# Mixture of experts after gated attention on one core: all experts for all tokens, or each token's two alone

## The chip, the cores and the metric

One core of a Trainium2 chip runs the whole program. The metric is the device time of one execution in microseconds (us). A core has the matrix engine (PE, its weight loads shown as PEld), the vector engine (DVE), the activation engine (ACT), GpSimd (POOL) and SyncE (SP, which here only issues DMAs). Each works through its own instructions in order; semaphores tie them together. PE writes to eight banks of PSUM, and each bank is 512 fp32 columns wide.

## What is computed

There are 8 batches of 128 tokens with 256 features. The first layer is a gated linear attention with 16 heads; of it this case needs only that its result is x1 = x + attention(x, ctx), one batch after the other. The second layer is

```
xf = layernorm(x1)                                   # 1024 x 256
probs = softmax(xf @ gate_w.T)                       # 8 experts
top_p, top_i = top_k(probs, 2)
out_e = (silu(xf @ fc1[e].T) * (xf @ fc2[e].T)) @ proj[e].T      # width 176 per expert
y = sum over the token's 2 chosen e of top_p * out_e
y += sigmoid(xf @ shared_gate) * ((silu(xf @ s1.T) * (xf @ s2.T)) @ sp.T)   # width 704
out = x1 + y
```

## The kernel before

All eight batches stay in SBUF. Attention goes batch by batch, in two units of 8 heads: SP loads the row maxima (L307, 512 KB, four buffers Z), POOL masks them (L361), ACT exponentiates (L458), PE makes the scores (L928), DVE multiplies (L676), PE makes the outputs (L944). Then come transposes (L954), the heads' norms with a power on POOL (L368), the residual and its statistics (L700 to L702), the second layer norm (L709) and its columns (L962, L494, L717).

The second layer takes groups of two batches (256 tokens). It runs in chunks of 128 features ("slots"): 6 of the shared layer and 11 of all eight experts laid side by side, 17 a group, 68 in all. A chunk is an up part (L1008, twelve matmuls, since columns and weights are each split into a high and a low f16 half and three of the four products are kept), tanh on ACT (L539), features on DVE (L783, L786; for experts L778, L779 and a product on POOL, L388) and a down part (L1027, two fp32 matmuls into bank pD). Every token goes through every expert. The routing sets the weight of the not chosen ones to zero: logits (L971), ranks (L740 to L746), probabilities (L752 to L763), and 11 "spread" matmuls a group (L991) that copy each token's weight to the rows of its expert, evicted by ACT (L523). The split of the weights (L594, L530, L617) runs once, over 17 slots, beside attention.

The order on each engine is written out by hand: for every kind of step a table (PE_AT, ACT_AT, DVE_AT, POOL_AT) gives the tick at which each instance stands in that engine's stream. A tick is a position and no time; one chunk takes four. The first chunk is at tick T0 = 103 and the chunks fill every fourth tick from there:

```
T0 = 103
    return [T0 + 4 * n + offset for n in range(NG * SLOTS)]
```

## Time and profile before

| | |
|---|---|
| median of 3 runs | 259.02 us (258.79 to 259.46) |
| the profiled execution | 259.09 us |
| its span (first to last instruction) | 257.3 us |
| mean granted clock of PE | 0.894 of full speed |
| busy: PE, DVE, ACT, POOL | 228.1, 155.6, 121.5, 115.6 us |

The profile is of one execution. A busy time is the sum in which an engine had an instruction in work; in a group's line the mean of a matmul holds its latency, so that what a matmul costs in a stream is read from the starts of neighbours. "Idle before" is the time for which the engine waited just before the instructions of a group, with what ended it. The granted clock is given as a share of 2.4 GHz.

### The profile page before, as it was taken

Reading aid. Unit: us, or ns where it says so; the run is one execution under the profiler, and the core shown is the slowest. Engines: PE = TensorE matmul, PEld = TensorE weight load, DVE = VectorE, ACT = ScalarE, POOL = GpSimd, SP = SyncE. Lnnn points to the kernel's source line nnn. Section 1 sums busy time; section 2 is a strip of 40 time slices with the busy share of each in tenths; the row PEclk is TensorE's granted clock in tenths of the full one; section 3 lists DMA queues with packets and bytes.
Section 4 is the critical chain, followed back from the end, with each engine's and each line's share of the span. In section 5 each row is a group of like instructions: output and inputs, shape, how many; then the busy total and the mean of one; then the engine's idle time right before and its main releaser. Section 6 shows DMA issues by size and latency. Waiting matters only on the chain.

```text
span 257.3 us, 5047 instructions
## 1 busy us (share of the span) xinstructions
PE 228.1 (89%) x1830; PEld 182.8 (71%) x1830; DVE 155.6 (60%) x407; ACT 121.5 (47%) x331; POOL 115.6 (45%) x150
## 2 busy tenths in 40 slices
PE   2899858481499999999999999999999999999995
PEld 1788746351268688887868788877788888778884
DVE  3849973868786655644793546378466358434332
ACT  1230592966377745434386438257643223451220
POOL 6829790849302734772520478211815741013331
PEclk9995555555569999999999999999999999999999
DMA  6995981340022102002202040001000000100001
GB/s 190 340 348 224 344 329 46 130 162 1 0 84 82 64 21 84 1 3 82 82 3 81 3 124 3 1 3 41 3 0 0 3 3 3 41 0 4 0 0 41
DMA packets 11624, 19.10 MB, mean 74 GB/s; under 512 B 1472, under 2 KB 5056, under 8 KB 11472
## 3 DMA queue, kind: packets, MB, share of 16 engines
q1 hardware_dynamic: 10880, 18.28, 20.6%
q10 hardware_dynamic: 720, 0.51, 0.7%
q8 instruction: 14, 0.23, 0.3%
q14 instruction: 10, 0.08, 0.1%
HBM read 17.67 MB, written 1.11 MB: 73 GB/s over the span
## 4 chain that ended last, share of the span: by engine, by line
PE 77%; DVE 9%; ACT 5%; POOL 2%; issue 2%; DMA 2%; ACTq 1%; DVEq 0%; POOLq 0%
PE pU L1008 32%; PE pD L1027 24%; PE pQ L928 6%; PE pT L886 3%; PE pO L944 3%; DVE Z L676 2%; DMA bias_sb<-bias_g 2%; ACT Z L458 2%; DVE up L617 2%; PE pT L991 1%; POOL hst L368 1%; ACT up L530 1%; PE pU L874 1%; PE pU L871 1%; PE pM L954 1%
## 5 line engine op out<-in xcount | busy, mean ns | idle before, releaser
L1008 PE MATMUL pU<-x2T,up 128*128 128x256 f16 x792 | 98.9, 275 | 0.8 <-DVE h_ff L786 0.7
L1008 PEld LDWEIGHTS pU<-x2T,up 128*128 128x128 f16 x792 | 76.4, 99 | 19.6 <-issue 3.6
L1027 PE MATMUL pD<-w_dn,h_ff 128*128 128x256 f32 (+1 forms) x272 | 71.5, 387 | 0.0
L388 POOL TENSOR_TENSOR h_ff<-p_ff,q_ff 128x256 f32<-128x256 f32 x44 | 32.4, 739 | 77.0 <-DVE p_ff L779 77.0
L539 ACT ACTIVATE s_ff<-pU,unscale 128x256 f32<-128x256 f32 (+1 forms) x68 | 31.9, 471 | 65.8 <-PE pU L1008 65.8
L1027 PEld LDWEIGHTS pD<-w_dn,h_ff 128*128 128x128 f32 (+1 forms) x272 | 46.5, 190 | 7.4 <-issue 2.8
L368 POOL TENSOR_TENSOR hst<-hst,half 128x16 f32<-128x16 f32 x8 | 23.7, 2966 | 39.6 <-DVE hst L695 39.2
L458 ACT ACTIVATE Z<-Z,a_tm 128x128 f32<-128x128 f32 x128 | 39.2, 390 | 0.0
L778 DVE TENSOR_TENSOR q_ff<-pU,w_up 128x256 f32<-128x256 f32 x44 | 18.6, 422 | 33.9 <-ACT s_ff L539 32.2
L928 PE MATMUL pQ<-qk,kT 32*128 32x128 f32 x256 | 24.1, 340 | 5.4 <-DVE Z L676 5.4
L928 PEld LDWEIGHTS pQ<-qk,kT 32*128 32x128 f32 x256 | 20.4, 237 | 9.1 <-DVE Z L676 6.3
L676 DVE SCALAR_TENSOR_TENSOR Z<-pQ,Z 128x512 f32<-128x512 f32 x32 | 20.5, 684 | 3.6 <-PE pQ L928 2.0
L783 DVE SCALAR_TENSOR_TENSOR p_ff<-s_ff,pU 128x256 f32<-128x256 f32 (+1 forms) x24 | 10.0, 416 | 13.9 <-ACT s_ff L539 13.8
L361 POOL TENSOR_SCALAR_AFFINE_SELECT Z<-Z 128x1024 f32<-128x1024 f32 x16 | 17.8, 1123 | 1.1 <-DMA Z<-m_rows 1.1
L779 DVE SCALAR_TENSOR_TENSOR p_ff<-s_ff,pU 128x256 f32<-128x256 f32 x44 | 18.1, 410 | 0.0
L886 PE MATMUL pT<-wqk,qk 128*128 128x32 f32 x64 | 12.8, 367 | 1.6 <-POOL wqk L347 0.8
L886 PEld LDWEIGHTS pT<-wqk,qk 128*128 128x128 f32 x64 | 12.3, 293 | 2.4 <-POOL wqk L347 1.2
L467 ACT ACTIVATE oT<-pO 128x512 f32<-128x512 f32 x8 | 4.8, 597 | 17.9 <-PE pO L944 17.9
L617 DVE SCALAR_TENSOR_TENSOR up<-w_up,wmul,up 128x512 f16<-128x512 f32 (+1 forms) x17 | 12.7, 790 | 0.7 <-ACT up L530 0.7
L944 PE MATMUL pO<-Z,va 128*32 128x128 f32 x256 | 12.5, 323 | 0.4 <-DVE Z L676 0.4
L786 DVE SCALAR_TENSOR_TENSOR h_ff<-p_ff,unscale,pU 128x256 f32<-128x256 f32 (+1 forms) x24 | 11.6, 482 | 0.8
L523 ACT ACTIVATE w_up<-pT,unscale 128x512 f32<-128x512 f32 x12 | 8.2, 686 | 7.6 <-PE pT L991 7.5
(121 smaller groups left out, 236.3 us busy)
## 6 DMA issues: line engine op xcount, KB each, us to landing
Z<-m_rows SPq DMA_DIRECT2D x16, 512.0 KB, 3.8
w_up<-up SPq DMA_DIRECT2D x3, 768.0 KB, 9.3
w_up<-up SPq DMA_DIRECT2D x3, 512.0 KB, 6.4
w_dn<-down SPq DMA_DIRECT2D x1, 1408.0 KB, 11.1
x_sb<-x SPq DMA_DIRECT2D x8, 128.0 KB, 4.0
out<-ctx_sb SPq DMA_DIRECT2D x8, 128.0 KB, 1.8
ctx_sb<-ctx_in SPq DMA_DIRECT2D x6, 128.0 KB, 4.1
w_dn<-down SPq DMA_DIRECT2D x1, 768.0 KB, 8.5
```

The source lines that it names most:

```text
L368: link(pool.tensor_tensor(hst[:, r, 4, :], hst[:, r, 3, :], half[:, :], ALU.pow))
L388: pool.tensor_tensor(h_ff[:, n % 4], p_ff[:, n % 2], q_ff[:, n % 2], ALU.mult).then_inc(he_ok, 1)
L458: last = act.activation(Z[:, n % ZB, i, :], Z[:, n % ZB, i, :], ACT.Exp, bias=a_tm[:, h:h + 1], scale=-1.0)
L539: act.activation(s_ff[f1, n % 2, :], pU[n % 2][f1, 0:TOK], ACT.Tanh, scale=unscale[f1, part(c), 0:1]).then_inc(s_ok, 1)
L676: dve.scalar_tensor_tensor(out=z[:, k], in0=pQ[k][:, :].rearrange("p (c i) -> p c i", c=2), scalar=DH ** -0.5, in1=z[:, k], op0=ALU.mult, ...
L778: dve.tensor_tensor(q_ff[:, n % 2, :], up2, cw[:, f, :], ALU.mult)
L779: dve.scalar_tensor_tensor(out=p, in0=t, scalar=1.0, in1=up1, op0=ALU.add, op1=ALU.mult)\
L886: last = pe.matmul(o, qk[:, b, i, :], wqk[:, i, :], start=(i == 0), stop=(i == 3))
L928: last = pe.matmul(pQ[k][:, i * S:(i + 1) * S], kT[j:j + 32, b, e, c, :], qk[j:j + 32, b, c, :], start=True, stop=True)
L944: last = pe.matmul(pO[32 * g:32 * g + 32, (2 * c + u) * S:(2 * c + u + 1) * S], va[:, b, at:at + 32], Z[:, n % ZB, i, :], start=True, stop ...
L1008: last = pe.matmul(pU[n % 2][:, w * TOK:(w + 1) * TOK], up16[:, c, a, w, kk, :], x2T[:, g % 2, part_x, kk, :], start=(kk == 0 and i == 0), ...
L1027: last = pe.matmul(pD[:, b * E:(b + 1) * E], h_ff[f2, n % 4, b * S:(b + 1) * S], w_dn[f2, c, :], start=(b == 0 and c in (0, NC_SH)), stop= ...
```

## The change

The shared layer stays as it was, 6 chunks a group, 24 in all, at ticks from FF. The experts go out of the chunks. In their place:

- **Rows.** The normalised rows are split into f16 halves before the transposes (high_rows on ACT, low_rows on DVE), and stand in a row of 258 words with the token's target row and its weight. POOL scatters each batch's rows twice, once per chosen expert, into a table `xs` in memory (rows_out, 16 indirect DMAs of 128 rows), with room for 1024 rows per expert. The table is filled with a padding row first, by five DMAs that ACT issues (fill).
- **Places.** A running count per expert, by small matmuls of the selection with a triangle of ones (places on PE), gives each token its row in the table (places on DVE). After the last group `tables` works out, for 23 tiles of 128 rows, the expert and the first row.
- **Tiles.** SP reads a row number into a register and loads the tile (twelve buffers). PE transposes it, multiplies it with its expert's weights, whose address comes from a register (two times three matmuls of 352 columns), transposes the features back and multiplies down. DVE weights the rows, POOL scatters them to `ys` (results_out, 23 indirect DMAs; padding rows are dropped).
- **End.** When all 23 have landed, SP loads the two rows of each token, batch by batch; POOL adds the pair, DVE adds the rest, and SP stores.

The expert weights are laid out by feature (w_ex, wd_ex) and loaded after the first maxima; the spread matmuls, c16, cT and the product on POOL are gone. The ticks of attention are laid closer (scores of batches 0 to 3 stand before tick 98). Cut to its core:

```diff
-NC_EX = NEX * FM // P
-SLOTS = NC_SH + NC_EX
+FE = NEX * FM
+F2 = FM - P
+CAP = B * S
+NT = 2 * CAP // P + NEX - 1
+XW = E + 2
+FILLS = 5
+FILL = CAP * NEX // P + 1
...
+FF = [98, 127, 154, 182]
+X0 = 216
+END = X0 + 4 * NT + 60
...
+def tiles(offset):
+    return [X0 + 4 * j + offset for j in range(NT)]
...
+               rows_out=[115, 139, 160, 209], results=tiles(16), pairs=[326, 334, 334, 340, 344, 348, 353, 361])
...
+             eup=tiles(-1), ht=tiles(6), edn=tiles(10))
...
+            sp.dma_start(w_dn[:, :, :], down).then_inc(in_dn, 16)
+            for i in range(PIECES):
+                sp.dma_start(w_ex[:, i // 2, i % 2, :], up_ex[i]).then_inc(in_up[1][i], 16)
+            sp.dma_start(wd_ex[:, :, :, :], down_ex).then_inc(in_dx, 16)
...
+            for g in range(NG):
+                sp.wait_ge(xs_in[g], 2 * GB * 16)
+            sp.wait_ge(table_ok, 1)
+            sp.wait_ge(C_ok, 2 * NU)
+            for j in range(NT):
+                if j >= XR:
+                    sp.wait_ge(T_full, T_AT["xt", j - XR])
+                    sp.wait_ge(ys_in[(j - XR) % YR], 16 * ((j - XR) // YR + 1))
+                row = sp.value_load(row_of[0:1, j:j + 1], min_val=0, max_val=(FILL - 1) * P)
+                sp.dma_start(xg[:, j % XR, :], xs[bass.ds(row, P), :]).then_inc(xg_in[j % XR], 16)
+            for i in range(YR):
+                sp.wait_ge(ys_in[i], 16 * ((NT - 1 - i) // YR + 1))
+            for b in range(B):
+                sp.dma_start(yt[:, b], ys.rearrange("(c b p) e -> b p c e", c=2, b=B)[b]).then_inc(yt_in[b], 16)
             for b in range(B):
...
+            def rows_out(g):
+                if g == 0:
+                    pool.wait_ge(filled, 16 * FILLS)
+                pool.wait_ge(slot_ok, g + 1)
+                for b in range(GB * g, GB * (g + 1)):
+                    pool.wait_ge(xlo_ok, b + 1)
+                    for c in range(2):
+                        pool.indirect_dma_start(out=xs[:, :], out_offset=bass.IndirectOffsetOnAxis(ap=slot[:, b, c:c + 1], axis=0),
+                                                in_=xrow[:, b % (2 * GB), c, :], in_offset=None).then_inc(xs_in[g], 16)
+            def results_out(j):
+                pool.wait_ge(ey_ok, j + 1)
+                to = xg[:, j % XR, E:E + 1].bitcast(I32)
+                pool.indirect_dma_start(out=ys[:, :], out_offset=bass.IndirectOffsetOnAxis(ap=to, axis=0),
+                                        in_=y_ex[:, j % YR, :], in_offset=None, bounds_check=2 * CAP - 1, oob_is_err=False)\
+                    .then_inc(ys_in[j % YR], 16)
+            def pairs(b):
+                pool.wait_ge(yt_in[b], 16)
+                pool.tensor_tensor(yt[:, b, 0], yt[:, b, 0], yt[:, b, 1], ALU.add).then_inc(pair_ok, 1)
...
+            def high_rows(b):
+                act.wait_ge(x2_ok, b + 1)
+                if b >= 2 * GB:
+                    act.wait_ge(xs_in[b // GB - 2], 2 * GB * 16)
+                    act.wait_ge(*x2_bank(b - 2 * GB)[1:])
+                act.activation(x16[:, b % (2 * GB), :, 0:E], x2[:, b % 2, :].unsqueeze(1).to_broadcast([P, 2, E]), ACT.Copy,
+                               scale=QSCALE).then_inc(xhi_ok, 1)
...
+            def fill(i):
+                lo, hi = FILL * i // FILLS, FILL * (i + 1) // FILLS
+                act.wait_ge(pool_const, 6)
+                act.dma_start(xs[lo * P:hi * P].rearrange("(i p) c -> p i c", p=P),
+                              pad[:, :].unsqueeze(1).to_broadcast([P, hi - lo, XW])).then_inc(filled, 16)
+            def row_columns(j):
+                act.wait_ge(T_full, T_AT["xt", j])
+                if j == 0:
+                    act.wait_ge(wlo_ok, NC_SH + 2 * PIECES)
+                if j >= 2:
+                    act.wait_ge(eup_ok, j - 1)
+                act.activation(xT[:, j % 2], pT[:, :].bitcast(F16)[:, 0:4 * S].rearrange("p (q s) -> p q s", s=S), ACT.Copy)\
+                    .then_inc(xT_ok, 1)
+            def expert_tanh(j):
+                act.wait_ge(eup_ok, j + 1)
+                if j >= 2:
+                    act.wait_ge(he_ok, j - 1)
+                act.activation(s_ex[:, j % 2, :], pQ[j % 2][:, 0:FM], ACT.Tanh, scale=unscale[:, 1, 0:1]).then_inc(se_ok, 1)
+            def feature_columns(j):
+                act.wait_ge(hT_full, j + 1)
+                if j >= 2:
+                    act.wait_ge(M_full, M_AT["edn", j - 2])
+                act.activation(hT[:, j % 2].rearrange("p q s -> p (q s)"), pO[:, 0:2 * S], ACT.Copy).then_inc(hT_ok, 1)
...
+            def low_rows(b):
+                dve.wait_ge(xhi_ok, b + 1)
+                r = b % (2 * GB)
+                dve.scalar_tensor_tensor(out=x16[:, r, :, E:2 * E], in0=x2[:, b % 2, :].unsqueeze(1).to_broadcast([P, 2, E]),
+                                         scalar=QSCALE, in1=x16[:, r, :, 0:E], op0=ALU.mult, op1=ALU.subtract)\
+                    .then_inc(xlo_ok, 1)
...
+                link(dve.tensor_reduce(rank[:, r, 0], gt, AX.X, ALU.add))
+                b0 = GB * g
+                dve.tensor_scalar(sel16[:, b0:b0 + GB, :], rank[:, r, 0], 2.0, None, ALU.is_lt).then_inc(sel_ok, 1)
+                if g < NG - 1:
+                    dve.wait_ge(sel_ok, g + 1)
+                    if g == 0:
+                        dve.wait_ge(in_late, 80)
+                    sum_in = cum16[:, g - 1, :] if g else cst16[:, 3 * P:3 * P + NEX]
+                    link(dve.tensor_tensor(cum16[:, NG - 1, :], sel16[:, b0, :], sel16[:, b0 + 1, :], ALU.add))
+                    dve.tensor_tensor(cum16[:, g, :], sum_in, cum16[:, NG - 1, :], ALU.add).then_inc(cum_ok, 1)
+                    dve.wait_ge(cum_ok, g + 1)
...
+            def places(g):
+                r = g % 2
+                b0, q0 = GB * g, 2 * r
+                at, top, mine = place[:, r, 0], place[:, r, 1], place[:, r, 2]
+                dve.wait_ge(M_full, M_AT["places", g])
+                dve.tensor_tensor(at, pM[:, 0:GB * NEX].rearrange("p (b e) -> p b e", e=NEX), sel16[:, b0:b0 + GB, :],
+                                  ALU.mult).then_inc(place_read, 1)
+                dve.wait_ge(place_read, g + 1)
+                dve.tensor_reduce(ends[:, r, 0], at, AX.X, ALU.add)
+                link(dve.tensor_reduce(ends[:, r, 1], at, AX.X, ALU.max))
+                dve.tensor_tensor(top, at, bc(ends[:, r, 1], NEX), ALU.is_equal)
+                dve.tensor_copy(slot[:, b0:b0 + GB, 1], ends[:, r, 1])
+                link(dve.tensor_tensor(slot[:, b0:b0 + GB, 0], ends[:, r, 0], ends[:, r, 1], ALU.subtract))
+                link(dve.tensor_tensor(mine, top, place[:, r, 3], ALU.mult))
+                link(dve.tensor_tensor(top, place[:, r, 3], mine, ALU.subtract))
                 if g >= 2:
-                    dve.wait_ge(M_full, M_AT["route_cols", g - 2])
-                link(dve.tensor_copy(c16[:, r, :, 0, :], rank[:, r, 0]))
-                dve.tensor_tensor(c16[:, r, :, 1, :], rank[:, r, 0], c16[:, r, :, 0, :], ALU.subtract).then_inc(c16_ok, 1)
+                    dve.wait_ge(xs_in[g - 2], 2 * GB * 16)
+                dve.tensor_copy(xrow[:, q0:q0 + GB, :, E].bitcast(I32),
+                                tok[:, b0:b0 + GB, :])
+                weight = xrow[:, q0:q0 + GB, :, E + 1]
+                dve.tensor_reduce(weight[:, :, 1], mine, AX.X, ALU.add)
+                dve.tensor_reduce(weight[:, :, 0], top, AX.X, ALU.add).then_inc(slot_ok, 1)
...
+            def tables():
+                at = GB * NEX
+                dve.wait_ge(M_full, M_AT["places", NG - 1])
+                dve.tensor_tensor(owns[:, 0], pM[:, at:at + NEX].unsqueeze(2).to_broadcast([P, NEX, NEX]), over,
+                                  ALU.is_gt).then_inc(place_read, 1)
+                dve.wait_ge(place_read, NG + 1)
+                link(dve.tensor_reduce(held[:, 0], owns[:, 0], AX.X, ALU.add))
+                link(dve.tensor_tensor(owns[:, 1], held[:, 0].unsqueeze(1).to_broadcast([P, NEX, NEX]), low, ALU.mult))
...
+                dve.tensor_scalar(row_of[:, :], line[:, 1], float((FILL - 1) * P), None, ALU.min).then_inc(table_ok, 1)
...
+            def expert_features(j):
+                t, p = s_ex[:, j % 2, :], p_ex[:, j % 2, :]
+                dve.wait_ge(se_ok, j + 1)
+                link(dve.scalar_tensor_tensor(out=p, in0=t, scalar=1.0, in1=pQ[j % 2][:, 0:FM], op0=ALU.add, op1=ALU.mult))
+                if j >= 2:
+                    dve.wait_ge(hT_full, j - 1)
+                dve.scalar_tensor_tensor(out=h_ex[:, j % 2, :], in0=p, scalar=unscale[:, 1, 1:2], in1=pQ[j % 2][:, FM:2 * FM],
+                                         op0=ALU.mult, op1=ALU.mult).then_inc(he_ok, 1)
+            def expert_out(j):
+                dve.wait_ge(M_full, M_AT["edn", j])
+                if j >= YR:
+                    dve.wait_ge(ys_in[j % YR], 16 * (j // YR))
+                dve.tensor_scalar(y_ex[:, j % YR, :], pM[:, 0:E], xg[:, j % XR, E + 1:E + 2], None,
+                                  ALU.mult).then_inc(ey_ok, 1)
+            def final_out(b):
+                dve.wait_ge(pair_ok, b + 1)
+                dve.wait_ge(y_ok, b + 1)
+                dve.tensor_tensor(o_sb[:, b, :], y_sb[:, b, :], yt[:, b, 0], ALU.add).then_inc(o_ok, 1)
...
+            def row_columns(j):
+                free(T_BEFORE, ("xt", j))
+                pe.wait_ge(xg_in[j % XR], 16 * (j // XR + 1))
+                for q in range(4):
+                    last = pe.transpose(pT[:, :].bitcast(F16)[:, q * S:(q + 1) * S], xg[:, j % XR, :].bitcast(F16)[:, q * P:(q + 1) * P], id16)
+                last.then_inc(T_full, 1)
+            experts = {}
+            def expert_up(j):
+                if j == 0:
+                    pe.wait_ge(wlo_ok, NC_SH + 2 * PIECES)
+                    pe.wait_ge(C_ok, 2 * NU)
+                    pe.wait_ge(table_ok, 1)
+                experts[j] = pe.value_load(expert_of[0:1, j:j + 1], min_val=0, max_val=NEX - 1)
+                pe.wait_ge(xT_ok, j + 1)
+                if j >= 2:
+                    pe.wait_ge(he_ok, j - 1)
+                for kk in range(2):
+                    for i, (a, part_x) in enumerate(((0, 0), (1, 0), (0, 1))):
+                        w = ex16[:, a, kk].rearrange("p w (e f) -> p w e f", f=FM)[:, :, bass.ds(experts[j], 1), :]
+                        last = pe.matmul(pQ[j % 2][:, 0:2 * FM], xT[:, j % 2, 2 * part_x + kk, :],
+                                         w.rearrange("p w e f -> p w (e f)"), start=(kk == 0 and i == 0), stop=(kk == 1 and i == 2))
+                last.then_inc(eup_ok, 1)
+            def feature_columns(j):
+                pe.wait_ge(he_ok, j + 1)
+                if j == 0:
+                    pe.wait_ge(oT_ok, B)
+                else:
+                    pe.wait_ge(hT_ok, j)
+                pe.transpose(pO[:, 0:S], h_ex[:, j % 2, 0:P], id32)
+                pe.transpose(pO[0:F2, S:2 * S], h_ex[:, j % 2, P:FM], id32).then_inc(hT_full, 1)
+            def expert_down(j):
+                free(M_BEFORE, ("edn", j))
+                if j == 0:
+                    pe.wait_ge(in_dx, 16)
+                pe.wait_ge(hT_ok, j + 1)
+                w = [wd_ex[0:n, bass.ds(experts[j], 1), i, :].rearrange("p e f -> p (e f)") for i, n in enumerate((P, F2))]
+                pe.matmul(pM[:, 0:E], hT[:, j % 2, 0, :], w[0], start=True, stop=False)
+                pe.matmul(pM[:, 0:E], hT[0:F2, j % 2, 1, :], w[1], start=False, stop=True).then_inc(M_full, 1)
```

## Rows read from the trace of the kernel before

**Rows 1.** The page: busy time, share of the span, instructions.
```profile
PE 228.1 (89%) x1830; PEld 182.8 (71%) x1830; DVE 155.6 (60%) x407; ACT 121.5 (47%) x331; POOL 115.6 (45%) x150
```
**Rows 2.** The page: granted clock in tenths and GB/s, in 40 slices.
```profile
PEclk9995555555569999999999999999999999999999
...
GB/s 190 340 348 224 344 329 46 130 162 1 0 84 82 64 21 84 1 3 82 82 3 81 3 124 3 1 3 41 3 0 0 3 3 3 41 0 4 0 0 41
```
**Rows 3.** Stretches: window, its length, busy by engine, clock, DMA share, GB/s.
```profile
30.00:60.00 30.00, 20.42 (x159) 15.85 (x159) 20.84 (x48) 23.11 (x65) 18.15 (x20) 0.50 0.47 172
60.00:75.00 15.00, 6.90 (x57) 5.06 (x58) 11.79 (x22) 7.68 (x19) 6.52 (x7) 0.51 0.10 36
75.00:90.00 15.00, 14.31 (x140) 10.70 (x138) 10.00 (x33) 11.39 (x35) 6.49 (x7) 1.00 0.18 61
90.00:105.00 15.00, 15.00 (x129) 12.12 (x126) 7.78 (x21) 8.06 (x25) 6.74 (x7) 1.00 0.12 47
```
**Rows 4.** Timeline of PE, 57 to 98 us: start, duration, what.
```profile
57.05 2.08 PE L928 MATMUL pQ<-qk,kT 32*128 32x128 f32 x16
...
72.05 4.10 PE L1008 MATMUL pU<-x2T,up 128*128 128x256 f16 x24
...
90.41 1.16 PE L928 MATMUL pQ<-qk,kT 32*128 32x128 f32 x16
...
92.47 1.47 PE L1008 MATMUL pU<-x2T,up 128*128 128x256 f16 x12
93.78 1.03 PE L1027 MATMUL pD<-w_dn,h_ff 128*128 128x256 f32 x4
94.64 1.47 PE L1008 MATMUL pU<-x2T,up 128*128 128x256 f16 x12
...
97.32 0.65 PE L944 MATMUL pO<-Z,va 128*32 128x128 f32 x16
```
**Rows 5.** Timeline of all engines, 250 us to the end.
```profile
250.61 3.62 PE L1027 MATMUL pD<-w_dn,h_ff 128*128 128x256 f32 x16
...
254.71 0.81 SPq L318 DMA_DIRECT2D out<-ctx_sb  x2
```
**Rows 6.** The page: the chain that ended last, by engine.
```profile
PE 77%; DVE 9%; ACT 5%; POOL 2%; issue 2%; DMA 2%; ACTq 1%; DVEq 0%; POOLq 0%
```
**Rows 7.** Groups of DVE: shapes, count, busy us, mean ns, idle before.
```profile
L676 DVE SCALAR_TENSOR_TENSOR Z<-pQ,Z 128x512 f32<-128x512 f32 x32 | 20.5, 684 | 3.6 <-PE pQ L928 2.0 <-ACT Z L458 1.5
L617 DVE SCALAR_TENSOR_TENSOR up<-w_up,wmul,up 128x512 f16<-128x512 f32 (+1 forms) x17 | 12.7, 790 | 0.7 <-ACT up L530 0.7
L786 DVE SCALAR_TENSOR_TENSOR h_ff<-p_ff,unscale,pU 128x256 f32<-128x256 f32 (+1 forms) x24 | 11.6, 482 | 0.8
L783 DVE SCALAR_TENSOR_TENSOR p_ff<-s_ff,pU 128x256 f32<-128x256 f32 (+1 forms) x24 | 10.0, 416 | 13.9 <-ACT s_ff L539 13.8
L700 DVE TENSOR_TENSOR x_sb<-x_sb,ht 128x256 f32<-128x256 f32 x8 | 6.1, 766 | 5.0 <-POOL ht L373 5.0
L740 DVE TENSOR_TENSOR cmpt<-lg 128x64 f32<-128x64 f32 x8 | 2.2, 272 | 0.1
L762 DVE CAST c<-rank 128x16 f16<-128x16 f32 x4 | 0.7, 175 | 0.1
```
**Rows 8.** The page's DMA issues: count, KB each, median us to landing.
```profile
Z<-m_rows SPq DMA_DIRECT2D x16, 512.0 KB, 3.8
...
x_sb<-x SPq DMA_DIRECT2D x8, 128.0 KB, 4.0
out<-ctx_sb SPq DMA_DIRECT2D x8, 128.0 KB, 1.8
```
**Rows 9.** Groups of POOL.
```profile
L368 POOL TENSOR_TENSOR hst<-hst,half 128x16 f32<-128x16 f32 x8 | 23.7, 2966 | 39.6 <-DVE hst L695 39.2
L361 POOL TENSOR_SCALAR_AFFINE_SELECT Z<-Z 128x1024 f32<-128x1024 f32 x16 | 17.8, 1123 | 1.1 <-DMA Z<-m_rows 1.1
L354 POOL TENSOR_TENSOR va<-ctx_sb,vmean 128x256 f32<-128x256 f32 x8 | 5.0, 621 | 0.7
```
**Rows 10.** Groups of ACT.
```profile
L458 ACT ACTIVATE Z<-Z,a_tm 128x128 f32<-128x128 f32 x128 | 39.2, 390 | 0.0
```
**Rows 11.** Groups of PE's weight loads, the up matmuls.
```profile
L1008 PEld LDWEIGHTS pU<-x2T,up 128*128 128x128 f16 x792 | 76.4, 99 | 19.6 <-issue 3.6 <-DVE h_ff L786 0.8
```

More of the change, by code:

```diff
@@ L72 @@
[L72 to L76 removed]
+    return [FF[n // NC_SH] + 4 * (n % NC_SH) + offset for n in range(NG * NC_SH)]
+def tiles(offset):
+    return [X0 + 4 * j + offset for j in range(NT)]
@@ L570, in _ @@
                     high_weights(c)
+                for i in due(t, ACT_AT["fill"]):
+                    fill(i)
         @block.vector
```

478 lines of the change are left out of this document (250 added, 228 removed).

## The prediction

> **What bounds the kernel now.** I read the page's busy shares first, then the slices with the granted clock, then the stretches, then the chain, then single lines. The busy shares put PE at 89% and DVE, the next, at 60% [rows 1]. The slices show that this is two kernels in a row. From 30 to 75 us the granted clock is 0.50 of full speed, 1.2 GHz, and PE is busy 20.42 of 30 and then 6.90 of 15 us; from 75 us on the clock is 1.00, 2.4 GHz, and PE is busy in all but fractions of each stretch [rows 2, 3]. The first up matmuls stand at 72.05 us [rows 4], the last down ones end at 254.2 [rows 5]. So: 72 us of attention start, in which nothing is full, then 182 us in which PE is the bound and every other engine waits for it; the chain says the same, PE 77%, DVE 9% [rows 6]. A chunk's price is read from starts, not from the means (these hold latency): twelve up matmuls start at 92.47 and the down ones at 93.78, 1.31 us or 0.109 each of 256 columns; the next chunk's start at 94.64, 0.86 for two fp32 down matmuls [rows 4]. A chunk costs 2.17 us; 68 of them, 148 us, and the rest of the 182 is attention and routing.
>
> **What the change takes off PE.** 44 expert chunks x 2.17 = 95.5 us; 44 spread matmuls of 256 columns at the same 0.109, 4.8; small transposes, 1. Sum 101. It adds 23 tiles. One has six f16 matmuls of 352 columns (0.109 x 352/256 = 0.15 each, 0.90), two fp32 down matmuls (0.86), four f16 and two fp32 transposes of 128 columns (some 0.10 each, 0.60, scaled from the 0.109 with the weight load for floor): 2.4 us, and 23 are 54. The number 23 is fixed: 2,048 chosen rows fill 16 tiles, eight experts' remainders up to 7 more, and all 23 always run, so no luck in the routing helps. Net PE work falls by 46 us. If PE stayed the bound all through, the answer would be 257.3 - 46 = 211. It does not stay so, because experts now start only when the last token is routed, and their results come home through memory.
>
> **Stage 1, to the first shared chunk.** The weights that must be split by then fall from 17 slots to some 8, 9 x 0.79 us less on DVE [rows 7] and the same on ACT; one more batch of attention is put in their place (8 us of PE at the low clock, where sixteen score matmuls take 2.08 us against 1.16 at the full one [rows 4]). The table of 65 x 128 rows of 1,032 bytes that ACT's queue clears is 8.6 MB, which at the 340 GB/s of the full slices [rows 2] is 25 us of all queues, beside maxima loads of 3.8 us [rows 8] that can grow to twice that. Four buffers stand before these. Bounds: 6 us gained, 8 lost. I take none: 72 us.
>
> **Stage 2, to the last batch's normalised columns.** Beside it lie 18 shared chunks, the scores of batches 4 to 7, the norms and x2 from 2 or 3 on, and three groups of routing. PE: 18 x 2.17 = 39; 8 score steps x 1.1, 9 output steps x 0.6 [rows 4], transposes and logits some 7: 61 us. DVE: 8 score steps of 1.28 (20.5 / 16), 10 [rows 7]; per batch 0.77 for the residual and some 2.8 for the others of 256 columns at 0.42 each, six batches, 21; expert weight splits, eight of 704 columns at about 0.9, 7; 18 features of two instructions (0.416 + 0.482), 16; shared outputs 2. Routing grows: a group had 18 instructions, and with the selection, the running counts and the places it has some 30, between 0.175 and 0.272 each [rows 7], 6.3 us with the hand-overs; three groups 19. Sum 75 us, with chained waits near 80. POOL: 6 batches x (2 x 1.12 + 2.97 + 2.3) [rows 9] = 45, less the early masks, plus 12 scatters. ACT: 35 of attention (4.9 a batch in decays alone [rows 10]), 8 tanh, 7 splits, 3 exponentials: 53. So **DVE takes PE's place**, 80 against 61, in the middle. Bounds: 61 (PE bound) and 95 (75 over 0.79, DVE's share in its fullest stretch after 30 us, 11.79 of 15 [rows 3]). I take 80: last columns at 152 us.
>
> **Stage 3, last columns to first tile.** This is a chain: logits and three DVE instructions 1.2; ranks and selection 2.6; places on PE 0.6; route part 2 and places on DVE 3.2; four indirect scatters on POOL; landing; SP reads a row number and issues, 0.5; landing; transposes and copy 1.2. No row shows an indirect DMA. Its issue on POOL lies between 0.62 us (POOL's lightest 128x256 row) and 2.97 (its dearest, 16 powers a row) [rows 9]; 128 row addresses are nearest in size to the mask's one pass, 1.12, so I take 1.2, four are 5. Landings lie between 1.8 (stores) and 4.0 (loads of 128 KB) [rows 8]; I take 2 and 3. Sum 20 us, against 13 of PE work (six chunks) to cover it: 7 us of PE idle. First tile at 172.
>
> **Stage 4, tiles.** ACT per tile: 0.6 + 0.35 + 0.4; DVE 0.35 + 0.4 + 0.42; POOL 1.2; PE 2.4. PE bounds, and the transposes of a tile are asked for 3.2 us after its up matmuls, more than tanh and features need (1.5). The register work (a loaded number and eight weight addresses a tile) shows in no row: at least nothing, if PE's sequencer runs ahead; at most what SP takes for an issue (0.81 for two [rows 5]) for each of nine, 3.6 us a tile, which alone would be above 2.4. Nearer to nothing, since the idle of PE's weight loads put down to issue is 3.6 us over 792 [rows 11]. 22 x 2.4 = 53: last tile starts at 225.
>
> **Stage 5, the way home.** Before: last matmul to the end 3 us [rows 5]. After, from the last tile's start: up 0.9, tanh and features 1.5, transposes and copy 0.9, down 1.1, weighting 0.5, scatter 1.2 + 2; only then eight loads of 256 KB, issued at 0.4 each and landing over 8 us (2.1 MB at 340 GB/s is 6, plus 2 of latency); last pair 0.8, sum 0.5, store 2.3. Sum 20: 245. The Trainium skill ("DMA: Bandwidth & Descriptors", Anatomy of one DMA) gives a POOL-issued DMA some 2.0 us fixed, issue and landing together; by it each scatter costs 2.3 in place of my 1.2 + 2, and the sum would be 245 in place of 247. No row here shows one.
>
> **The sum.** 72 + 80 + 20 + 53 + 20 = 245 us of span; the profiled run was 259.09 with a span of 257.3, so 1.8 more: **247 us**, against 259.09 there and a median of 259.02, the same within 0.1. That is 4.7% less. A measurement of this kernel can tell some 0.3%, 0.8 us, from no change.
>
> **The rivals.**
> (a) PE stays the bound in stage 2 (61 for 80): the tasks are listed so that DVE's routing fills its idle 40%. For it: DVE was busy only 60% of the span before [rows 1]. Against it: 75 us of DVE work can't be packed into 61. A mixture, with stage 1 at 68, gives 231. Chance 0.20.
> (b) Slower: POOL's indirect DMA becomes the pace. Its place: one per tile, 23 of them, and the four in stage 3. At x us each, 22 tiles cost x - 2.4 more and the five exposed ones x - 1.2, so it decides from x = 2.4 and ends slower than before from x = 2.6. At the upper bound of 2.97 it is 12.5 + 8.9 more: 268. For it: POOL's rows are slow and in order. Against it: 23 intervals of 2.4 us with nothing else on POOL. Register work on PE past 2.9 us a tile would look the same. Chance 0.15 together.
> (c) Slower: the granted clock stays at 0.50 in stage 2 (or in part of the tiles). For it: between 30 and 60 us PE was busy 68% of the time and stood at 0.50 [rows 3], and stage 2 has PE at 61 of 80, 76%. Against it: at half clock the same work takes some 105 us and PE is full again, which is what it was when the clock rose near 75. Half of stage 2 at 1.2 GHz costs 20 us: 267. The Trainium skill ("TensorE: Matmul & The Clock Gate", Part 1) says that half rate is the default and activity lifts it, and warns of idle gaps; by it stages 2 and 3 are where the clock is at risk, and the trace agrees so far that full clock came with dense up matmuls. Chance 0.13.
> (d) Near parity or otherwise: stage 2 at 95 us, the loads of stage 1 colliding: 255 to 262. Chance 0.10.
> Forecast as summed: 0.42, its own range 238 to 255.
> That the change doesn't do what it says is excluded by the fixed count of tiles.
>
> Faster 0.42 + 0.20 + 0.04 = 0.66; same 0.05; slower 0.29. The range takes in most of (a) and of (b) and (c): 229 to 271.
>
> **What would show it.** Right: first shared chunk near 72; DVE above 80% busy between 75 and 150 with PE under 85%; a PE gap of some 7 us before the first register-addressed matmul near 172; tiles every 2.4 us with PE full at clock 1.00; 15 us with PE idle at the end. Wrong: tile pace above 2.7 with POOL or PE's queue as releaser; clock 0.50 past 80 us; POOL's scatter rows above 2 us.

## The result and the profile after

The changed kernel takes 263.09 us (median of 4 runs, 262.75 to 264.11) against 259.24 for the kernel before on the same chip (4 runs): a ratio of 1.0156, 95% interval 1.0123 to 1.019. I forecast 247.0, 4.7% faster; it is 1.6% slower. A ratio leaves out the executions that fell in a second, slower state of the chip, in which the profiles of two later runs were taken (wide_pieces at 262.11 us, wide_from_sp at 260.15). The profile after is of the longest of the four executions, 264.11 us. Its page, where it answers [rows 1, 2, 6] (busy; granted clock and GB/s in 40 slices; chain):

```profile
span 262.1 us, 4799 instructions
PE 197.1 (75%) x1473; PEld 144.8 (55%) x1473; DVE 158.8 (61%) x444; ACT 122.1 (47%) x333; POOL 130.0 (50%) x155
PEclk9999999999999777999799999999999999999555
GB/s 206 304 161 359 419 401 119 325 286 348 270 358 187 80 4 80 163 80 81 3 81 4 0 3 52 30 83 85 120 139 62 104 86 78 62 40 22 4 276 204
PE 55%; DVE 17%; issue 8%; ACT 8%; DMA 7%; SPq 2%; POOL 1%; ACTq 0%; DVEq 0%; POOLq 0%
```

PE lost 31 us of its busy time and has 55% of the chain where it had 77%; DVE, ACT, DMAs and idle time put down to issue share the rest. PE's timeline has the marks of my five stages (first shared up, last batch's columns, first tile's up, last tile's up and down):

```profile
82.38 2.64 PE L1187 MATMUL pU<-x2T,up 128*128 128x256 f16 x12
...
161.12 0.38 PE L1141 MATMUL pM<-cst,xrow 128*128 128x128 f16 x4
...
182.14 1.07 PE L1228 MATMUL pQ<-ex,w_ex 128*128 x6 [0.42 <-issue]
...
236.21 1.06 PE L1228 MATMUL pQ<-ex,w_ex 128*128 x6
...
241.74 1.17 PE L1249 MATMUL pM<-wd_ex,w_ex 128*128 x2 [0.67 <-ACT w_ex L635]
242.84 1.22 PE L1250 MATMUL pM<-wd_ex,w_ex 48*128 x2
```

| stage | forecast | measured | off |
|---|---|---|---|
| 1, to the first shared up | 72 | 82.4 | +10.4 |
| 2, to the last batch's columns (161.5) | 80 | 79.1 | -0.9 |
| 3, to the first tile's up | 20 | 20.6 | +0.6 |
| 4, to the last tile's up | 53 | 54.1 | +1.1 |
| 5, to the end | 20 | 25.9 | +5.9 |
| span | 245 | 262.1 | +17.1 |

Three middle stages came out within 1.1 us each; the first and the last missed. For stage 1, ACT's timeline from 43 us shows why (ACTq is its queue of DMA issues, "<-issue" idle time that nothing in the profile released):

```profile
43.91 0.45 ACTq L610 DMA_DIRECT2D xs<-pad  x1
...
48.53 0.40 ACTq L610 DMA_DIRECT2D xs<-pad  x1
...
48.97 6.35 ACTq L610 DMA_DIRECT2D xs<-pad  x1
...
55.36 0.25 ACT L535 ACTIVATE eM<-pM 128x96 f32<-128x96 f32 x1 [3.82 <-issue]
...
57.81 4.67 ACTq L610 DMA_DIRECT2D xs<-pad  x1
...
62.53 0.31 ACT L571 ACTIVATE hst<-hst,tiny 128x16 f32<-128x16 f32 x1 [4.20 <-issue]
```

Two of the five fill DMAs take 6.35 and 4.67 us to issue where the others take 0.4, and ACT's next instruction waits behind each, 3.82 and 4.20 us. The stretches after, where they answer [rows 3], and the DMA issues, where they answer [rows 8]:

```profile
30.00:60.00 30.00, 20.27 (x169) 16.05 (x168) 16.05 (x33) 17.14 (x51) 10.77 (x11) 1.00 0.90 297
60.00:75.00 15.00, 7.91 (x73) 6.01 (x74) 8.49 (x14) 7.68 (x24) 7.42 (x7) 1.00 1.09 317
75.00:90.00 15.00, 8.25 (x77) 5.81 (x78) 10.69 (x25) 12.49 (x28) 7.38 (x6) 0.94 0.61 202
90.00:105.00 15.00, 11.60 (x94) 8.38 (x93) 14.00 (x44) 9.39 (x30) 9.06 (x8) 0.72 0.10 37
```
```profile
xs<-pad ACTq DMA_DIRECT2D x5, 1677.0 KB, 15.9
Z<-m_rows SPq DMA_DIRECT2D x16, 512.0 KB, 4.6
kT<-xs SPq DMA_DIRECT2D x23, 129.0 KB, 2.1
...
Z<-ys SPq DMA_DIRECT2D x8, 256.0 KB, 5.0
```

The DMA share goes from 0.47 and 0.10 in the first two stretches to 0.90 and 1.09, and the maxima loads from 3.8 to 4.6 us. So two causes offer themselves: the pieces of the fill hold ACT at its own issues (theory A), or the bytes of the fill slow the loads (theory B).

### The profile page after: what moved, and what is told of

Read it like the earlier page. It is cut to its first block, busy times and chain, and to the rows that moved or that the text cites. A ratio compares the mean times of both kernels' runs of the same rounds, so it can differ in the third digit from the quotient of the medians.

```text
span 262.1 us, 4799 instructions
## 1 busy us (share of the span) xinstructions
PE 197.1 (75%) x1473; PEld 144.8 (55%) x1473; DVE 158.8 (61%) x444; ACT 122.1 (47%) x333; POOL 130.0 (50%) x155
## 4 chain that ended last, share of the span: by engine, by line
PE 55%; DVE 17%; issue 8%; ACT 8%; DMA 7%; SPq 2%; POOL 1%; ACTq 0%; DVEq 0%; POOLq 0%
PE pQ L1228 8%; PE pM L1250 6%; PE pU L1187 6%; PE pD L1201 5%; PE pT L1063 5%; PE pQ L1105 5%; DVE Z L786 4%; PE pM L1249 4%; ACT Z L544 4%; PE pO L1121 3%; DVE ex L729 3%; PE pO L1239 2%; DMA Z<-ys 2%; PE pT L1210 2%; DMA x_sb<-x 1%
## 5 line engine op out<-in xcount | busy, mean ns | idle before, releaser
L461 POOL DMA_INDIRECT ys<-w_ex,kT x23 | 22.6, 983 | 49.6 <-DVE w_ex L964 49.6
L1187 PE MATMUL pU<-x2T,up 128*128 128x256 f16 x264 | 37.1, 295 | 5.6 <-DVE w_up L937 5.6
L1187 PEld LDWEIGHTS pU<-x2T,up 128*128 128x128 f16 x264 | 26.8, 105 | 13.2 <-DVE w_up L937 6.3
L786 DVE SCALAR_TENSOR_TENSOR Z<-pQ,Z 128x512 f32<-128x512 f32 x32 | 20.6, 685 | 13.2 <-ACT Z L544 8.8
L1201 PE MATMUL pD<-w_dn,w_up 128*128 128x256 f32 (+1 forms) x96 | 25.6, 392 | 1.2 <-DVE x_sb L945 1.2
L1228 PE MATMUL pQ<-ex,w_ex 128*128 x138 | 24.4, 313 | 0.8 <-issue 0.8
L454 POOL DMA_INDIRECT xs<-xrow,slot x16 | 16.1, 1009 | 10.1 <-DVE xrow L901 6.1
L646 ACT ACTIVATE w_up<-pU,unscale 128x256 f32<-128x256 f32 (+1 forms) x24 | 11.2, 466 | 19.0 <-PE pU L1187 18.7
L1121 PEld LDWEIGHTS pO<-Z,va 128*32 128x32 f32 x256 | 7.8, 134 | 20.9 <-DVE Z L786 19.3
L1201 PEld LDWEIGHTS pD<-w_dn,w_up 128*128 128x128 f32 (+1 forms) x96 | 16.4, 189 | 4.4 <-DVE x_sb L945 1.3
L1250 PE MATMUL pM<-wd_ex,w_ex 48*128 x46 | 16.5, 440 | 0.0
L620 ACT ACTIVATE w_ex<-pT 128x512 f16<-128x512 f16 x23 | 13.6, 592 | 4.2 <-PE pT L1210 4.2
L1249 PE MATMUL pM<-wd_ex,w_ex 128*128 x46 | 14.4, 395 | 1.3 <-ACT w_ex L635 1.3
## 6 DMA issues: line engine op xcount, KB each, us to landing
xs<-pad ACTq DMA_DIRECT2D x5, 1677.0 KB, 15.9
```

The costliest lines, as they stand in the source:

```text
L461: pool.indirect_dma_start(out=ys[:, :], out_offset=bass.IndirectOffsetOnAxis(ap=to, axis=0), in_=y_ex[:, j % YR, :], in_offset=None, bound ...
L786: dve.scalar_tensor_tensor(out=z[:, k], in0=pQ[k][:, :].rearrange("p (c i) -> p c i", c=2), scalar=DH ** -0.5, in1=z[:, k], op0=ALU.mult, ...
L1121: last = pe.matmul(pO[32 * g:32 * g + 32, (2 * c + u) * S:(2 * c + u + 1) * S], va[:, b, at:at + 32], Z[:, n % ZB, i, :], start=True, stop ...
L1187: last = pe.matmul(pU[n % 2][:, w * TOK:(w + 1) * TOK], up16[:, c, a, w, kk, :], x2T[:, g % 2, part_x, kk, :], start=(kk == 0 and i == 0), ...
L1201: last = pe.matmul(pD[:, b * E:(b + 1) * E], h_ff[f2, n % 4, b * S:(b + 1) * S], w_dn[f2, c, :], start=(b == 0 and c == 0), stop=(c == NC_ ...
L1228: last = pe.matmul(pQ[j % 2][:, 0:2 * FM], xT[:, j % 2, 2 * part_x + kk, :], w.rearrange("p w e f -> p w (e f)"), start=(kk == 0 and i == ...
```

## The experiments

Each ratio is to the kernel before on the same chip, with its 95% interval; the changed kernel's is 1.0156. Stage marks are from each run's profile; those of profiles of kernels with the same first part differ by up to 4 us (first up at 74.96 to 78.74 in five that issue the old fill from SP), so only larger steps count, and ratios decide. Part of that scatter has a visible sign, told in the last section: in the profiles after, small_fill, wide_pieces, wide_from_sp, more_vector and paired_rows the matmuls of the first 30 us are slower than in the others.

### The fill: its queue, its pieces, its bytes

**small_fill**, only the tiles that stay partly empty on these inputs:

```
-  xs[lo * P:hi * P] <- pad, in FILLS DMAs
+  for e in range(2 * i, 2 * i + 2): xs[(8 * e + 1) * P:(8 * e + 3) * P] <- pad;  i == 4: the last tile
```

> The fill of the expert table is cut to the tiles that stay partly empty for these inputs (tiles 1 and 2 of each expert and the last: 17 of 65, so 26 per cent of the bytes and 26 per cent of the 1032-byte pieces); the routed rows and the output are as before. Theory A, ACT is held at its own DMA issues because the fill's many pieces fill its queue: no issue on ACT over 1 us, first shared chunk's up at 73 to 76 us instead of 82.4, time 254 to 256. Theory B, the fill's bytes slow the Z loads and with them the attention: the same numbers here, but the Z loads back at a median under 4.0 us. Theory C, the late stage 1 comes from the order of the work or from the clock: first up still at 80 to 83, time 261 to 264.

**few_bytes**, the same and 48 x 128 pieces of 8 bytes to an idle table:

```
+  act.dma_start(idle_rows[12 * i * P:12 * (i + 1) * P, E:XW] ..., pad[:, E:XW] to [P, 12, 2])
```

> The same cut fill, and beside it 48 tiles of 128 pieces of only 8 bytes each to an idle table, so that ACT's queue gets as many pieces as in the changed kernel but 27 per cent of the bytes. Theory A (pieces in ACT's queue): again issues of several us on ACT, first up at 80 to 83 us, time 261 to 264. Theory B (bytes): as small_fill, first up at 73 to 76, 254 to 256. If the small pieces drain so fast that the queue never fills, A gives issues of 1 to 3 us and 256 to 259.

**wide_pieces**, the fill from 13 pad rows side by side:

```
-  xs[lo * P:hi * P].rearrange("(i p) c -> p i c") <- pad to [P, hi - lo, XW]
+  xs[lo * P:hi * P].rearrange("(p i) c -> p (i c)") <- wide        # [P, 13 * XW], in wd_ex's space
```

> All 8.6 MB are filled, from a block of 13 pad rows built in the space of the down weights, so in pieces of 13.4 KB: 640 pieces in place of 8320; the down weights are loaded behind it. Theory A: no issue on ACT over 1 us, first up at 73 to 77, time 254 to 257 though all bytes are there. Theory B: first up at 80 to 83, time 261 to 264, Z loads as slow as after the change (median 4.6, longest 9.1).

**fill_from_sp**, the old pieces from SP:

```
+  maxima_in(n);  if 4 <= n < 9: sp.dma_start(<fill n - 4>)
```

> The same five fill DMAs issued by SP between the Z loads 4 to 8, in place of ACT. Theory A: ACT no longer stops, but SP does in its place, for about the same 11 us over two issues, and the Z loads behind them are late: first up between 76 and 84, time 255 to 264, and the stall shows as an SP issue of 4 to 7 us. Theory B: no change from the changed kernel, first up 80 to 83, time 261 to 264, Z loads as before.

| run | ratio | ACT idle at issue | first up | first tile | span |
|---|---|---|---|---|---|
| small_fill | 1.0034 (0.9992 to 1.0076) | none | 78.4 | 178.4 | 257.6 |
| few_bytes | 1.0144 (1.0084 to 1.0205) | 6.66 and 2.37 | 80.0 | 180.0 | 260.2 |
| wide_pieces | 0.9988 (0.9954 to 1.0022) | none | 78.2 | 180.3 | 260.0 |
| fill_from_sp | 0.9975 (0.9932 to 1.0018) | none | 76.2 | 177.8 | 257.2 |

Theory A holds. ACT's queue in few_bytes, where all that was added to small_fill is 6,144 pieces of 8 bytes:

```profile
45.80 3.36 ACTq L613 DMA_DIRECT2D xs<-pad  x1
...
49.19 0.49 ACTq L618 DMA_DIRECT2D idle_rows<-pad  x1
49.73 4.42 ACTq L613 DMA_DIRECT2D xs<-pad  x2
...
54.81 0.25 ACT L536 ACTIVATE eM<-pM 128x96 f32<-128x96 f32 x1 [6.66 <-issue]
```

The number of pieces ahead in the queue holds ACT, nearly whatever they carry: with 27% of the bytes the time is back at the changed kernel's, and without the pieces (small_fill), or with few of them and all bytes (wide_pieces), the stop is gone. wide_pieces also moves the load of the down weights (2,048 KB) behind the fill; fill_from_sp leaves it in place and gains as much, so that move is not needed for the result. The Trainium skill ("DMA: Bandwidth & Descriptors", Issuing engines are not separate DMA queues) says that issuing from more engines saves only "the time on the sequencer it takes to initiate the DMA, which is usually small relative to the DMA itself"; here that time was 6.35 and 4.67 us against 15.9 to landing, on an engine that is in every batch's chain, and it decided. SP is held in the same way, as theory A had it. In fill_from_sp its fills take 0.47 to 1.28 us to issue, but the maxima load behind a fill then takes up to 6.79, where no maxima issue took over 0.47 in the changed kernel:

```profile
51.31 1.01 SPq L369 DMA_DIRECT2D xs<-pad  x1
53.31 5.95 SPq L354 DMA_DIRECT2D Z<-m_rows  x1
59.30 1.14 SPq L369 DMA_DIRECT2D xs<-pad  x1
60.49 6.79 SPq L354 DMA_DIRECT2D Z<-m_rows  x1
```

It costs little there, since SP mostly waits for free buffers anyway (72.4 us ahead of its maxima loads in the changed kernel); still POOL stands 7.2 us for two late loads, where it stood for none. So the stop follows the queue, and what changed is who can afford it. But my size was wrong by half: the three that free ACT bring 1.2 to 1.8% (3 to 4.7 us), not 8. The profiles of like kind say the same: first up at 78.4 and 78.2 (small_fill, wide_pieces) against 82.4, and at 76.2 (fill_from_sp) against 80.0 (few_bytes). With no stop it stands at 76 to 78 us, not at 72.

### What bounds the way to the first tile

The first four runs stand on fill_from_sp, the others on wide_from_sp (at the end of the next part). **more_vector** and **more_tensor** add work to each of the 24 shared chunks, **fixed_expert** prices the register addressing:

```
+  more_vector:  DVE's product (t + 1) * up1 is made twice
+  more_tensor:  three matmuls into pU[n % 2][:, 0:TOK], written over by the next
-  fixed_expert: experts[j] = pe.value_load(expert_of[0:1, j:j + 1])
+                experts[j] = j // 3
```

> On the kernel with the fill issued from SP (fill_from_sp, 257.7 us; first up at 76.2, first tile's up at 177.8, so 101.5 us between): in every one of the 24 shared chunks DVE does its first feature product twice (0.41 us and a link each, 10 to 11 us in all). Theory D, DVE is the bound of the stretch to the first tile, as the forecast took it: the stretch grows by 9 to 11 us, time 266 to 269. Theory P, PE is still the bound there: it grows by at most 3, time 258 to 261. Theory O, no engine bounds it and the written order's chains do: both this run and more_tensor grow by a part, 4 to 8 us each.

> On the same kernel: PE does three more 128x256 fp16 matmuls in every shared chunk (24 x 3 x 0.12 = 8.8 us at the full clock) that write what the next ones write over. Theory D: the stretch grows by at most 3 us, time 258 to 261. Theory P: it grows by 8 to 10, time 265 to 268. Theory O: a part, 3 to 7 us.

> On the same kernel: the up and down matmuls of tile j take expert j // 3, a constant, in place of the number in a register; the load of the register on PE is left out too, so most rows meet the wrong expert's weights. If the registers cost what PEld's idle time marked as issue suggests (two gaps of 0.33 us in each tile of 2.54), the pace falls to 2.0 to 2.3 us and the time by 6 to 12, to 246 to 252. If the gaps are only where the weight load waits for the matmuls ahead of it (PE itself shows no idle), the pace stays 2.5 and the time 256 to 258.

more_vector: 1.0263 (1.0171 to 1.0354), 265.25 us; first tile at 182.9. more_tensor: 1.0197 (1.0126 to 1.0268), 263.53 us; first tile at 181.3. Against 0.9975 that is 7.4 us (by the intervals 5 to 10) for 10.1 us of DVE work and 5.7 (4 to 8) for some 8.8 of PE work: each engine's added work is paid by about two thirds. The ratio alone does not quite exclude full payment by DVE, but the stages do. Stage 2 takes 84.5 us in more_vector where it takes 80.2 in paired_rows, a profile of like kind, 4.3 for 18 of the 24 added products (some 7.6 us), and stage 3 takes 20.9 where it took 20.6. In more_tensor the two stages take 83.3 and 22.2 where fill_from_sp's take 80.6 and 20.9. So neither engine bounds the whole stretch: theory O, by these two. The stretches of fill_from_sp say how both can be:

```profile
76.00:106.00 30.00, 20.88 (x186) 15.51 (x187) 24.01 (x65) 22.90 (x63) 18.53 (x19) 0.77 0.55 139
106.00:136.00 30.00, 26.35 (x258) 20.07 (x258) 23.86 (x72) 18.80 (x60) 18.21 (x18) 0.89 0.20 68
136.00:166.00 30.00, 27.58 (x238) 21.32 (x236) 25.99 (x99) 11.98 (x37) 15.35 (x16) 0.94 0.06 19
```

DVE leads by 24 to 21 in the first 30 us, PE by 26 to 24 and 28 to 26 after.

fixed_expert: 0.9976 (0.994 to 1.0013), no change; tiles 2.54 us apart as before. From 185 to 230 us its weight loads show the same idle time marked issue that I had suspected (6.0 and 6.0 us in fill_from_sp too), so that is no cost of registers:

```profile
L1255 PEld LDWEIGHTS pM<-wd_ex,w_ex 48*128 48x128 f32 x36 | 5.3, 184 | 6.0 <-issue 6.0
L1244 PEld LDWEIGHTS pO<-cst,w_ex 128*128 128x128 f32 x18 | 2.5, 138 | 6.0 <-issue 6.0
```

**roots_on_act** and **plain_multiply** (on wide_from_sp) shorten the chain of each batch (POOL's power of -0.5 over 16 heads):

```
-  pool.tensor_tensor(hst[:, r, 4, :], hst[:, r, 3, :], half, ALU.pow)
+  roots_on_act:   act: Ln, then Exp with scale -0.5
+  plain_multiply: pool ... ALU.mult
```

> On the kernel with the fill issued from SP: the head norms' power of -0.5 (POOL, 128x16, 3.0 us mean, 8 times) becomes a logarithm and an exponential on ACT (about 0.25 us each by its 128x16 rows), so each batch's chain from attention to routed rows is some 2.4 us shorter while ACT gets 4 us more and no other engine's work changes but POOL's. Theory O, the chains between the engines set the stretch to the first tile: first up 2 to 4 us sooner, first tile's up 4 to 8 us sooner, time 250 to 255. Theory D or P, an engine's work sets it: the gain is under 1.5 us, time 256.5 to 259.

> On wide_from_sp: the head norms' power on POOL becomes a multiplication (3.0 us to about 0.2, 8 times), nothing goes to ACT, so the rows are not normed rightly and the routing differs. Theory O, chains between the engines: the first tile's up 4 to 9 us sooner, time 247 to 252. Theory D or P, engine work: under 1.5 us of gain. It is the clean form of roots_on_act, where ACT's ten table loads of 1.28 us came in.

roots_on_act (on fill_from_sp): 1.0458 (1.0413 to 1.0503), 271.33 us, the slowest of all. ACT's groups show what I had not priced:

```profile
L587 ACT ACT_TABLE_LOAD x5 | 6.4, 1283 | 0.1
L588 ACT ACT_TABLE_LOAD x5 | 6.4, 1283 | 0.1
```

From the fourth batch on, once tanh is in use, each logarithm and the exponential behind it load a table, ten loads and 12.8 us on ACT in all. The Trainium skill ("ScalarE: Activation LUTs", Table sets: the hidden batching unit) puts a logarithm and an exponential into one set, one load for both; the trace agrees only for the three batches ahead of the first tanh, where the pair needs none of its own. The Trainium skill ("ScalarE: Activation LUTs", What ACT_TABLE_LOAD costs) gives 1,283 ns for a load, and the trace agrees with that. plain_multiply is the clean test: 0.9883 (0.9847 to 0.9919) against 0.9852 (0.9797 to 0.9907) of its base wide_from_sp, no gain for 8 x 2.7 us less on POOL (the kernel leaves out the power, so its rows are not normed; the rest of its work is the same). The head norm's chain is not what bounds the stretch, and theory O in that form falls.

**filler_early** and **filler_late** put idle fp32 matmuls where PE stands at half rate:

```
+  if t in range(45, 98, 2):   # late: range(84, 111, 2)
+      pe.matmul(pD[:, 0:2 * P], id32, cst[:, 0:2 * P])
```

> On wide_from_sp: 27 more 128x256 fp32 matmuls on PE, one in every second step of the written order from the first scores to the first shared up, into the bank of the shared down (0.8 us each at half the clock, 0.4 at full). Theory K, the half-rate clock to 97 us costs part of stages 1 and 2: the clock rises before 76 us, the first ups take 1.47 us in place of 2.7, and the time falls by 2 to 5 in spite of the added work. Otherwise the added work delays the scores and the time rises by 2 to 8.

> As filler_early, but 14 matmuls in the steps 84 to 110, about 62 to 100 us, where PE is 65 to 75 per cent busy at the half rate. Theory K: the rate doubles by 85 us in place of 97, three ups save 1.25 us each and the time falls by 1 to 4. Otherwise it rises by 1 to 5.

0.9869 (0.9809 to 0.993) and 0.9921 (0.9886 to 0.9956), no gain either. In filler_early the rate did rise for a while, from 1.2 to 2.4 GHz by the durations: PE was busy all of 60 to 70 us, the score groups from 68.3 us on and the first up run at the full rate, and after PE stood idle 3.49 us for ACT it is lost again:

```profile
72.43 1.16 PE L1115 MATMUL pQ<-qk,kT 32*128 32x128 f32 x16 [2.11 <-DVE Z L795]
...
77.65 1.47 PE L1197 MATMUL pU<-x2T,up 128*128 128x256 f16 x12
...
84.98 2.08 PE L1115 MATMUL pQ<-qk,kT 32*128 32x128 f32 x16
86.99 2.74 PE L1197 MATMUL pU<-x2T,up 128*128 128x256 f16 x12
```

The up is no earlier for it (77.7): PE waits for DVE ahead of the scores there, and its rate is covered. Only one of the first three ups was lifted in each of these profiles, so what the full rate all through would be worth is not shown; what is shown is that 27 added matmuls cost nothing there that the ratio can tell.

**split_later** moves DVE's and ACT's eight splits of the experts' weights out of the first 30 us, and **split_later_max_early** DVE's four maxima ahead as well:

```
-  whi=[..., 93, 94, 95, 95, 95, 98, 104, 106],           wlo=[..., 94, 96, 98, 100, 102, 104, 106, 108]
+  whi=[..., 110, 116, 122, 128, 134, 140, 148, 156],     wlo=[..., 112, 118, 124, 130, 136, 142, 150, 158]
-  wmax=[20, 22, 24, 26, 73, 73, 82, 86]
+  wmax=[20, 22, 24, 26, 53, 54, 56, 60]                  # the second run
```

> On wide_from_sp (255.6): the eight splits of the experts' up weights (0.87 us each on ACT, 0.86 to 1.2 on DVE) go from the steps 93 to 108, where DVE is busy 24 to 26 of 30 us and makes nearly the whole chain, to the steps 110 to 158. Theory E, the stretch is bound by DVE for its first 30 us and by PE (27 of 30) after: the first 30 us lose 7 us of DVE work and the time falls by 3 to 6, to 249.5 to 252.5; from 106 us on PE is as busy as before. Theory O, chains between engines without a bound: under 1.5 us either way, 254 to 257. If the splits are now in the way where DVE is busy 26 of 30 us (136 to 166), the gain is given back there: 254 to 258 with a first third that is shorter.

> As split_later, and DVE's four maxima over the same weights (1.6 us each) go from the steps 73 to 86 to 53 to 60, about 40 to 50 us, where DVE is idle 4 of 10 us. Theory E: the first up comes 1 to 3 us sooner and the time is 0 to 3 below split_later. If they delay the first score products: the first up is 0 to 3 us later and the time 0 to 3 above it.

0.9917 (0.9887 to 0.9947) and 1.0032 (0.9993 to 1.007): the one at or a little above its base (0.9852, the intervals overlap), the other clearly above it. split_later's stretches, and then fill_from_sp's over the second one:

```profile
76.00:106.00 30.00, 26.41 (x244) 19.68 (x245) 23.36 (x69) 23.19 (x68) 23.20 (x22) 0.74 0.53 172
106.00:151.00 45.00, 35.79 (x336) 27.36 (x333) 38.01 (x121) 26.19 (x79) 24.11 (x22) 0.89 0.08 27
```
```profile
106.00:151.00 45.00, 40.18 (x384) 30.51 (x383) 36.99 (x121) 25.48 (x81) 26.51 (x25) 0.89 0.14 46
```

The first 30 us got what theory E said: PE does 26.4 us of work there in place of 20.9 while DVE's splits are away. From 106 to 151 it is the other way round, PE 35.8 in place of 40.2 with DVE at 38 of 45: the gain is given back. In fill_from_sp DVE is busy 80 to 87% of each third from 76 to 166, and work moved from one place of it only moved the wait. The run with the maxima early is 1.2% slower than split_later. Its first up stands at 78.0 in place of 76.2, which is within the scatter of the profiles, so that the maxima delay the first score products is a guess.

### The way home, and the tiles

**paired_rows** (a token's two rows side by side), **pairs_on_dve** (the pair sums on DVE) and **nineteen_tiles**, all on fill_from_sp:

```
+  paired_rows:    token index 2 * t + c;  yt[:, b] <- ys.rearrange("(b p c) e -> b p c e")[b]
+  pairs_on_dve:   dve.tensor_tensor(yt[:, b, 0], yt[:, b, 0], yt[:, b, 1], ALU.add), POOL's left out
+  nineteen_tiles: NT = 2 * CAP // P + NEX - 5
```

> On the same kernel: the result table holds a token's two rows side by side (row 2 t + c in place of t + 1024 c), so that the loads at the end move pieces of 2 KB in place of 1 KB. If the eight loads (2.1 MB, the last back about 8.7 us after the first is issued) are bound by the number of pieces, the end comes 1.5 to 4 us sooner: 253.5 to 256. If they are bound by the bytes or by their issue, or if the scatters get slower by it, no change: 257 to 258.5.

> On the same kernel: the sums of a token's two rows at the end go from POOL (8 x 0.74 us, in line with DVE's 8 x 0.68) to DVE, which then does two additions for each batch. If the two engines slow each other and the hop between them costs, each addition falls to 0.41 us and the end comes 1 to 2 us sooner: 255.5 to 257. If the loads' arrival sets it, no change: 257 to 258.5.

> On the same kernel: 19 tiles in place of 23; on these inputs the experts hold 239 to 285 rows and need 19, so the last four tiles compute on pad rows alone and are left out (on other inputs rows would be missing). If the tiles are bound by PE at 2.54 us each and nothing else ends with them, the time falls by 10.2 us, to 247 to 248.5. If the results' scatters or the loads behind them set the end, it falls by less than 8.

paired_rows: 1.0003 (0.9966 to 1.004), no gain. pairs_on_dve: 0.9945 (0.9916 to 0.9975), 0.8 us under fill_from_sp by the ratios, in which the intervals overlap. The groups at the end, first after, then with the sums on DVE:

```profile
256.32 2.27 POOL L468 TENSOR_TENSOR Z<-Z 128x256 f32<-128x256 f32 x3 [0.52 <-DMA Z<-ys]
257.07 2.14 DVE L970 TENSOR_TENSOR ctx_sb<-x_sb,Z 128x256 f32<-128x256 f32 x3 [0.66 <-POOL Z L468]
```
```profile
249.88 0.42 DVE L973 TENSOR_TENSOR Z<-Z 128x256 f32<-128x256 f32 x1
250.34 0.42 DVE L974 TENSOR_TENSOR ctx_sb<-x_sb,Z 128x256 f32<-128x256 f32 x1
```

Beside POOL an addition of DVE took 0.71 us (2.14 / 3), alone 0.42. nineteen_tiles, a single execution: 244.92 us, 12.8 under fill_from_sp's median for four tiles less. From the first tile's up to the end its profile has 68.2 us against 79.4, 11.2 for the four where PE's pace makes 10.2; its first tile also stands 2.9 us earlier, which is within the scatter of the marks. On these inputs the last four tiles compute on pad rows alone.

**all_mended**, and **wide_from_sp**, which has both fill edits and the pair sums on DVE:

> The fill issued from SP, the roots on ACT and the pair sums on DVE together. By theory O the gains add: 257.7 less 4 to 7 less 1 to 2 gives 249 to 253, below both kernels. By theory D or P 255 to 257.5.

> The two fill edits together, and the pair sums on DVE: SP issues the five fills between the Z loads, from the 13-row block, 640 pieces of 13.4 KB. In wide_pieces one such fill landed in 10.0 us where the 1032-byte pieces took 15.9, and in pairs_on_dve (257.3) the queues are full from 40 to 86 us. If the piece size is what keeps the Z loads late there, the first up comes 1 to 3 us sooner and the time is 254 to 256.5. If the later half of the stretch sets its end, 256.5 to 258.

all_mended carries the ten table loads: 1.042 (1.0393 to 1.0448), 269.64 us. wide_from_sp is faster than the kernel before and than the changed one: 255.64 us median of 6 against 258.58, ratio 0.9852 (0.9797 to 0.9907) from four of the six. Its fill DMAs land in 11.0 us each where the 1,032-byte pieces from SP took 16.0, and SP is held at no maxima load (0.47 us at most). It is below pairs_on_dve beyond both intervals; as it also loads the down weights later, which of the two edits brings that is not separated.

## Why the prediction was wrong, by its steps

**What bounded the kernel, and what comes off PE**: right. PE did not stay the bound. Its busy time fell by 31 us, though, not by 46. The tiles cost what I took (53.7 us busy between the first and the last up), but the matmuls that both kernels have are slower in the mean, 372 ns against 340 for the scores and 295 against 275 for the ups. In part they run at the half rate for longer: a score group still takes 2.08 us at 90 us, where the kernel before had 1.16 there [rows 4]. The rest is not explained.

**Stage 1 is the step that failed, with stage 5 behind it**: "Bounds: 6 us gained, 8 lost. I take none: 72 us." It was 10.4 us lost, outside my bounds. I had the fill's bytes and even the loads that it slows, but took a DMA's issue to cost its engine 0.4 us and never asked what the issue itself waits for; the queue was ACT's, and ACT is in every batch's chain. Taking that away brings 3 to 4.7 us, some 4 of the 10.4. The other 6 stay open. Two things bear on them. The exchange of nine splits for a batch of attention, which I priced at nothing, put 56.2 us of PE's work ahead of the first up where there had been 47.0, and took DVE's from 51.5 only to 46.7; it was not tried alone. And this profile is one of those with slow first matmuls, with the first up some 2 us later than in the others.

**Stage 2**: 79.1 against 80, in part by luck, for the reason was too simple. I had DVE at 75 us of work and PE at 61; they have 66.6 and 63.8 of the 79.1. DVE's added work is paid by two thirds or less, as is PE's: the bound passes from one to the other, and the written order lets neither be filled. So the stage is a near tie with waits on both sides, and no DVE bound. Rival (a), PE as the bound all through at 61 us, did not come, and DVE's added work would have cost nothing by it.

**Stages 3 and 4**: right, but for the 7 us of PE idle in stage 3: it is 3.7, as PE has 17 us of work there and not 13. The chain runs as I had it: the first of the last four scatters starts 7.9 us after the last columns, the four take 4.8. A scatter's issue takes 0.98 to 1.01 us in the mean (I took 1.2), which ends rival (b), and its landing 2.4 to 3.1 from the start of the issue. The average tile takes 54.1 / 22 = 2.46 us (I took 2.4), and registers cost nothing that shows.

**Stage 5**: mis-sized by 5.9 us. From the last tile's up to its down matmuls 5.5 us, not 3.3, as the down parts of two tiles ahead are still in the way; the down ones run at the half rate, 2.3 and not 1.1 (1.17 and 1.22 above, 0.59 and 0.70 within the tiles); from the first load's issue to the last pair sum 10.7, not 8.8; the rest is hand-overs of up to 0.8 us and a store that takes 2.9.

**The rivals**: (c), the half clock, was half true: the first three shared ups take 2.64 to 2.74 us, up to 101 us. Where the fillers lifted it, the time did not fall. The result lies 1.1 us above (d), "the loads of stage 1 colliding: 255 to 262", chance 0.10, by another mechanism than the one I named for it. The sign was lost by stage 1 and stage 5 together, 16.3 of the 17.1 us; neither alone would have used up the 12 us that I had forecast as gain.
